# Gate logits from raw rows inside the FFN pipeline, and the tile table behind the opening of the second attention

### What is the reference?

```python
xn = _layernorm(x)                       # x: 32 x 256 x 128, 8192 tokens
x = x + _L0_attn_ref(xn, ...) + _L0_ffn_ref(xn, w_gate, w_up, w_down)   # FFN on FP4-quantized rows and weights
xn = _layernorm(x)
x = x + _L1_attn_ref(xn, ...) + _L1_ffn_ref(xn, wg, bg, Wgate, Wup, Wdown)

def _layernorm(x, eps=1e-05):
    m = jnp.mean(x, axis=-1, keepdims=True)
    v = jnp.var(x, axis=-1, keepdims=True)
    return (x - m) / jnp.sqrt(v + eps)

def _L1_ffn_ref(x, wg, bg, Wgate, Wup, Wdown):     # 8 experts, two for each token
    xf = x.reshape(-1, d)
    logits = xf @ wg.T + bg
    vals, idx = jax.lax.top_k(logits, 2)
    masked = jnp.full_like(logits, -jnp.inf).at[rows, idx].set(vals)
    weights = jax.nn.softmax(masked, axis=-1)
    for e in range(8):
        g = xf @ Wgate[e].T
        u = xf @ Wup[e].T
        out = out + (g * jax.nn.sigmoid(g) * u) @ Wdown[e].T * weights[:, e:e + 1]
```

### What was edited?

The gate weights are loaded at the kernel's start and their mean over the 128 inputs is taken off, so that raw rows give the logits up to rstd and the bias. In the FFN pipeline TensorE also turns the raw rows of a batch that has been added and statistics taken, beside the quantized rows of a later batch; ScalarE copies both in one instruction; TensorE multiplies them by `wgt` behind the down projection and leaves the raw logits in free columns of PSUM. Its FFN loop is unrolled. The route block takes the logits from PSUM with four products and one bias add; ScalarE writes the normalised rows to `y`, one instruction a tile; the preparation of the distances moves behind the mask; a base is added before the ranks' prefix sum, with a sign turned in `tri`. The table's computation moves to VectorE's opening of the second attention, in two halves, and the first expert loads and the pad scatters wait for it.

```diff
@@ -257,6 +259,9 @@
 
                 sp.dma_start(w_lr[:, :], w_lr_t).then_inc(lr_loaded, 16)
                 sp.dma_start(att_sb[:, :], att).then_inc(lr_loaded, 16)
+                for dst, src in ((wgt[:, :], wg_t), (bgb[:, :], bg.broadcast_to((P, NE))),
+                                 (dd[:, :], distance_decay.broadcast_to((P, 1)))):
+                    sp.dma_start(dst, src).then_inc(lr_loaded, 16)
                 load_xT(0)
                 load_x(0)
                 load_xT(1)
@@ -301,6 +306,7 @@
             @block.vector
             def _(dve):
                 dve.wait_ge(wm_ready, 1)
+                dve.tensor_tensor(wgt[:, :], wgt[:, :], bank[6][:, 2 * D:2 * D + NE], ALU.subtract)
                 dve.tensor_tensor(wc[:, :], w_lr[:, :], bank[6][:, 0:2 * D], ALU.subtract).then_inc(wc_ready, 1)
                 quant = fp4_steps(dve, w_nat[:, :], w_amax[:, :], w_scale[:, :], w_inv[:, :], wq_t1[:, :],
                                   wq_t2[:, :], w_nat[:, :], WC // BLK)
@@ -352,9 +358,10 @@
                                            att_sb[:, s * H0:(s + 1) * H0], start=True, stop=True)
                     mm.then_inc(scored, 1)
 
-                pe.wait_ge(lr_loaded, 32)
+                pe.wait_ge(lr_loaded, 80)
                 pe.wait_ge(consts_ready, 1)
-                pe.matmul(bank[6][:, 0:2 * D], part_of[:, :], w_lr[:, :], start=True, stop=True).then_inc(wm_ready, 1)
+                pe.matmul(bank[6][:, 0:2 * D], part_of[:, :], w_lr[:, :], start=True, stop=True)
+                pe.matmul(bank[6][:, 2 * D:2 * D + NE], part_of[:, :], wgt[:, :], start=True, stop=True).then_inc(wm_ready, 1)
                 pe.wait_ge(wc_ready, 1)
                 features(0)
                 for p in range(1, PR):
...
@@ -602,13 +609,16 @@
         xa, xs, xi = (sb0(f"f_{v}", [P, 2 * S // BLK]) for v in ("xa", "xs", "xi"))
         qa, qs, qi = (ring(f"f_{v}", HB // BLK) for v in ("qa", "qs", "qi"))
         hq, q1, q2, sg = (ring(f"f_{v}", HB) for v in ("hq", "q1", "q2", "sg"))
-        xqT, hqT = ring("f_xqT", S), ring("f_hqT", 2 * DC * P)
+        xqT, hqT = ring("f_xqT", 2 * S), ring("f_hqT", 2 * DC * P)
         ly = sb0("f_ly", [P, 2 * S])
         mr, mr2 = sb0("f_mr", [P, NT]), sb0("f_mr2", [P, NT])
         gate = banks[:, 0:2 * BANK].rearrange("p (k c) -> p k c", c=BANK)[:, :, 0:FI]
         up = banks[:, 2 * BANK:4 * BANK].rearrange("p (k c) -> p k c", c=BANK)[:, :, 0:FI]
         H_BANKS = banks[:, 4 * BANK:6 * BANK].rearrange("p (k c) -> p k c", c=BANK)
         D_BANK, X_BANK = bank[6], bank[7]
+        RAW = 5
+        LG_AT = DC * P
+        assert NP * 2 * NE <= BANK - S and NP * NE <= BANK - LG_AT
 
         fx_norm, fx_added, fx_sub, fx_quant = sem("f_x_norm"), sem("f_x_added"), sem("f_x_sub"), sem("f_x_quant")
         xqT_full, xqT_copied, gu_ready, silu_ready = sem("f_xqT_full"), sem("f_xqT_copied"), sem("f_gu_ready"), sem("f_silu")
@@ -804,8 +814,9 @@
                 def copy_xqT(b, j):
                     act.wait_ge(xqT_full, b + 1)
                     if at_least(b, 2):
-                        act.wait_ge(gu_ready, b - 1)
-                    act.activation(xqT[j][:, :], X_BANK[:, 0:S], ACT.Copy).then_inc(xqT_copied, 1)
+                        act.wait_ge(gu_ready, b - 1 if at_most(b, NB) else NB)
+                    lo, hi = 0 if at_most(b, NB - 1) else S, 2 * S if at_least(b, RAW) else S
+                    act.activation(xqT[j][:, lo:hi], X_BANK[:, lo:hi], ACT.Copy).then_inc(xqT_copied, 1)
 
                 def silu(b, j):
                     act.wait_ge(gu_ready, b + 1)
@@ -827,8 +838,7 @@
                         silu(b + 1, 1 - j)
                     if at_least(b, 1):
                         copy_hqT(b - 1, 1 - j)
-                    if at_most(b, NB - 4):
-                        copy_xqT(b + 3, 1 - j)
+                    copy_xqT(b + 3, 1 - j)
 
                 def body(i):
                     if at_most(i, NP - 3):
@@ -846,17 +856,37 @@
                 copy_xqT(2, 0)
                 pairs(act, body)
                 copy_hqT(NB - 1, 1)
+                act.wait_ge(xqT_full, NB + 4)
+                act.activation(xqT[1][:, :], X_BANK[:, :], ACT.Copy).then_inc(xqT_copied, 1)
                 ln_sqrt(act, var_ready, std_ready, 3)
 
             @block.tensor
             def _(pe):
+                def turn_raw(m, lo):
+                    pe.wait_ge(ffn_added, m + 1)
+                    for k in range(2):
+                        mm = pe.transpose(X_BANK[:, lo + k * P:lo + (k + 1) * P], x[:, bass.ds(m * S + k * D, D)], ident[:, :])
+                    return mm
+
                 def turn_x(b, p, j):
-                    pe.wait_ge(fx_quant, p + 1)
+                    if at_most(b, NB - 1):
+                        pe.wait_ge(fx_quant, p + 1)
                     if at_least(b, 1):
                         pe.wait_ge(xqT_copied, b)
+                    if at_most(b, NB - 1):
+                        for k in range(2):
+                            mm = pe.transpose(X_BANK[:, k * P:(k + 1) * P], xq[:, j * S + k * D:j * S + (k + 1) * D], ident[:, :])
+                    if at_least(b, RAW):
+                        mm = turn_raw(b - RAW, S)
+                    mm.then_inc(xqT_full, 1)
+
+                def logits(pm, jm, src):
+
                     for k in range(2):
-                        mm = pe.transpose(X_BANK[:, k * P:(k + 1) * P], xq[:, j * S + k * D:j * S + (k + 1) * D], ident[:, :])
-                    mm.then_inc(xqT_full, 1)
+                        o = D_BANK[:, bass.ds(S + (pm * 2 + k) * NE, NE)] if jm == 0 else \
+                            bank[4 + k][:, bass.ds(LG_AT + pm * NE, NE)]
+                        mm = pe.matmul(o, src[:, k * P:(k + 1) * P], wgt[:, :], start=True, stop=True)
+                    return mm
 
                 def gate_up(b, j):
                     pe.wait_ge(xqT_copied, b + 1)
@@ -879,7 +909,7 @@
                                               ident[:, :])
                     mm.then_inc(hqT_full, 1)
 
-                def down(b, j):
+                def down(b, j, pm=None):
                     pe.wait_ge(hqT_copied, b + 1)
                     if at_least(b, 1):
                         pe.wait_ge(ffn_added, b)
@@ -889,17 +919,24 @@
                             o = (k * DC + c) * P
                             mm = pe.matmul(D_BANK[:, k * D:(k + 1) * D], hqT[j][0:m, o:o + P], wdn[0:m, c * D:(c + 1) * D],
                                            start=(c == 0), stop=(c == DC - 1))
-                    mm.then_inc(ffn_ready, 1)
+                    if pm is None:
+                        mm.then_inc(ffn_ready, 1)
+                        return
+                    if j == 0:
+                        mm.then_inc(ffn_ready, 1)
+                    pe.wait_ge(xqT_copied, b + RAW)
+                    mm = logits(pm, 1 - j, xqT[j][:, S:2 * S])
+                    if j == 1:
+                        mm.then_inc(ffn_ready, 1)
 
                 def step(b, p, j):
                     if at_most(b, NB - 2):
                         gate_up(b + 1, 1 - j)
                     if at_least(b, 1):
                         turn_h(b - 1, 1 - j)
-                    if at_most(b, NB - 4):
-                        turn_x(b + 3, p + 1 + j, 1 - j)
+                    turn_x(b + 3, p + 1 + j, 1 - j)
                     if at_least(b, 1):
-                        down(b - 1, 1 - j)
+                        down(b - 1, 1 - j, p - 1 if at_least(b, 2) else None)
 
                 def body(i):
                     step(i * 2, i, 0)
@@ -909,9 +946,16 @@
                 turn_x(1, 0, 1)
                 gate_up(0, 0)
                 turn_x(2, 1, 0)
-                pairs(pe, body)
+                for i in range(NP):
+                    body(i)
                 turn_h(NB - 1, 1)
                 down(NB - 1, 1)
+                pe.wait_ge(xqT_copied, NB + 3)
+                turn_raw(NB - 2, 0)
+                turn_raw(NB - 1, S).then_inc(xqT_full, 1)
+                pe.wait_ge(xqT_copied, NB + 4)
+                for jm in range(2):
+                    logits(NP - 1, jm, xqT[1][:, jm * S:(jm + 1) * S])
         l0.close()
 
 
...
-        DIST_AT, MASK_AT, GAP_AT = 9, 21, 22
+        MR_AT, MASK_AT, GAP_AT, DIST_AT = 1, 19, 20, 28
...
-                                 (wgt[:, :], wg_t), (bgb[:, :], bg.broadcast_to((P, NE))),
-                                 (dd[:, :], distance_decay.broadcast_to((P, 1)))):
...
-                sp.wait_ge(w1_loaded[0], 128)
+                sp.wait_ge(w1_loaded[0], 80)
...
@@ -1000,45 +1028,28 @@
                 pool.tensor_copy(y_tiles[:, 0:NT, D].bitcast(I32), row_id[:, :]).then_inc(zeroed, 1)
                 pool.tensor_copy(spare[:, :].rearrange("p (k w) -> p k w", w=RW)[:, :, D].bitcast(I32), spare_id[:, :])\
                     .then_inc(spare_made, 1)
-                pool.memset(tri[:, :], 1.0).then_inc(iotas, 1)
+                pool.memset(tri[:, :], 0.0).then_inc(iotas, 1)
```

(142 more changed lines are left out.)

32 lines of the change are left out of this document (3 added, 29 removed).

### What did one profiled run look like?

One profiled execution on the slowest core, in us unless ns is written; L12 is line 12 of the kernel. 1 busy time (PEld: TensorE's weight loads), 2 busy tenths in 40 slices (PEclk: granted clock), 3 DMA queues, 4 the chain that ended last, 5 costly groups with the idle time before them and its releaser, 6 DMA issues.

```text
span 1711.1 us, 40996 instructions
## 1 busy us (share of the span) xinstructions
PE 1403.1 (82%) x10969; PEld 1137.6 (66%) x10970; DVE 1237.0 (72%) x4038; ACT 720.6 (42%) x1408; POOL 888.9 (52%) x1235
## 2 busy tenths in 40 slices
PE   8893565666656178889999999999999999999976
PEld 5681344444456055558888888888888888888854
DVE  5547999999956667776777676777667677766767
ACT  2211333334223178884444444444444444444445
POOL 0001666666620476753565565566556556555645
PEclk9667888778855589989999999999999999999998
DMA  6000000000030254556555666556556656656676
GB/s 217 1 0 0 1 0 0 0 0 0 1 84 0 47 107 95 96 94 147 135 146 134 128 138 144 135 135 144 133 128 139 140 137 137 143 133 129 135 176 209
DMA packets 145859, 165.44 MB, mean 97 GB/s; under 512 B 16304, under 2 KB 95984, under 8 KB 145680
## 3 DMA queue, kind: packets, MB, share of 16 engines
q1 hardware_dynamic: 137040, 146.72, 38.0%
q0 software_dynamic: 8768, 18.11, 4.0%
HBM read 128.83 MB, written 35.94 MB: 96 GB/s over the span
## 4 chain that ended last, share of the span: by engine, by line
PE 41%; DVE 12%; issue 7%; ACT 2%; DMA 2%; DVEq 1%; POOL 1%; SPq 1%; POOLq 0%; ACTq 0%
PE bank L1463 13%; PE bank L1485 8%; PE bank L1495 7%; DVE sc L1767 5%; PE bank L1470 5%; PE bank L1527 4%; PE bank L1446 1%; PE bank L1442 1%; DVE yx L1724 1%; ACT pt L1591 1%; DVE hh L1685 1%; DVE at L1707 1%; POOL sc L1822 1%; ACT sc L1597 1%; DVE rmx L1767 1%
## 5 line engine op out<-in xcount | busy, mean ns | idle before, releaser
L1767 DVE CUSTOM_DVE_ANT_0 sc<-bank,decay 128x256 f32<-128x256 f32 x1024 | 388.4, 420 | 304.0 <-PE bank L1527 302.7
L1822 POOL TENSOR_SCALAR sc<-sc,rmx 128x256 f32<-128x256 f32 x768 | 385.2, 512 | 379.2 <-DVE rmx L1767 375.6
L1591 ACT ACTIVATE pt<-bank 128x512 f32<-128x512 f32 x512 | 304.7, 595 | 197.3 <-PE bank L1485 181.1
L1485 PE MATMUL bank<-ident,sc 128*128 128x128 f32 x2048 | 329.5, 280 | 20.9 <-POOL sc L1822 16.5
L1463 PE MATMUL bank<-yx,wst 128*128 128x128 f32 x2208 | 277.0, 279 | 31.5 <-DVE yx L1724 28.7
L1463 PEld LDWEIGHTS bank<-yx,wst 128*128 128x128 f32 x2208 | 257.1, 192 | 58.7 <-DVE yx L1723 43.6
L1485 PEld LDWEIGHTS bank<-ident,sc 128*128 128x128 f32 x2048 | 237.9, 142 | 62.9 <-issue 20.4
L1527 PE MATMUL bank<-kst,qst 96*128 96x256 bf16 x1024 | 200.5, 277 | 32.4 <-DMA kst<-qk_parts 17.0
L1586 ACT ACTIVATE hh<-bank 128x512 f32<-128x512 f32 x138 | 82.5, 598 | 246.4 <-PE bank L1463 246.4
L867 PE MATMUL bank<-wgu,f_xqT 128*128 128x352 f32 x256 | 114.5, 606 | 85.9 <-DVE f_hq L686 85.4
L1837 POOL DMA_INDIRECT moe_slot_rows<-yx,xr x138 | 149.3, 1082 | 28.1 <-issue 24.6
(11 more groups left out here) (273 smaller groups left out, 2201.9 us busy)
## 6 DMA issues: line engine op xcount, KB each, us to landing
wst<-in_w_gate_t_dram SPq DMA_DIRECT2D x141, 256.0 KB, 2.9
wst<-in_w_up_t_dram SPq DMA_DIRECT2D x141, 256.0 KB, 3.8
qk_parts<-qkp SPq DMA_DIRECT2D x32, 384.0 KB, 2.4
qst<-qk_parts SPq DMA_DIRECT2D x192, 64.0 KB
kst<-qk_parts SPq DMA_DIRECT2D x192, 64.0 KB
xr<-moe_x_rows SPq DMA_DIRECT2D x144, 65.0 KB, 2.8
xT<-in_h_t_dram SPq DMA_DIRECT2D x8, 512.0 KB, 8.5
y<-moe_slot_rows SPq DMA_DIRECT2D x8, 512.0 KB, 16.2
```

Of the source, the lines that this page charges most:

```text
L1485: mm = pe.transpose(T_BANK[u % 2][:, c * S + i * P:c * S + (i + 1) * P], sc[u % 4][:, i * S + c * P:i * S + (c + 1) * P], ident[:, :])
L1591: act.activation(pt[PT[u]][:, :], T_BANK[u % 2][:, :], ACT.Exp, scale=-1.0).then_inc(exped, 1)
L1767: ins = dve.tensor_tensor_reduce(sc[s % 4][:, i * S:(i + 1) * S], S_BANK[s % 2][:, i * S:(i + 1) * S], decay[:, i * S:(i + 1) * S], 1.0, - ...
L1822: pool.tensor_scalar(sc[s % 4][:, i * S:(i + 1) * S], sc[s % 4][:, i * S:(i + 1) * S], -1.0, rmx[:, q:q + 1], ALU.mult, ALU.add).then_inc( ...
```

### How fast was the old version?

| | |
|---|---|
| time, median of 3 (lowest to highest) | 1706.35 us (1706.29 to 1714.68) |
| profiled execution, its own time | 1712.89 us |
| its span in the trace | 1711.1 us |
| VectorE busy over the span | 1237.0 us (72%) |
| TensorE busy over the span | 1403.1 us (82%) |
| ScalarE, GpSimd busy over the span | 720.6 us (42%), 888.9 us (52%) |
| in the FFN, 130 to 420 us: TensorE, VectorE, ScalarE, GpSimd busy | 166.94, 263.17, 92.89, 166.79 us of 290.00 |

### What was predicted before the run?

The prediction took the chain through VectorE in the route block between the FFN and second attention as the bound, with ScalarE ending the block after the change. Sum: 1706.35 - 51.6 + 1.8 + 2.0 = 1658.5 us, range 1649 to 1669.

### What happened to the run time?

Faster: a run takes 2.6% less time than it did.

The changed kernel takes 1662.62 us, median of 4 runs (1662.16 to 1663.97), against 1707.31 us before (1706.29 to 1714.68): 44.7 us less, a ratio of 0.9737 with a 95% interval of 0.9708 to 0.9766. The profiled span went from 1711.1 to 1662.2 us, 48.9 us less.

What follows compares the result with a forecast made beforehand.

Steps and rivals of the forecast that it cites:

- The main term: Route block between FFN and second attention: its end moves from 574.1 to 522.5 us, saving 51.6 us.
- the start: Kernel start: three more loads issued ahead of the first xT give back about 1.8 us.
- ScalarE sets the block's end: Route block: ScalarE's 64 normalised tiles, two halves of 13 us, end near 522.5 us, VectorE near 520.
- The wait for GpSimd's sixth constant: Route block: VectorE's bias add waits for this constant, 4.3 us behind the block's start, until about 496.6 us.
- The table is free in the opening: Second attention's opening: the table needs about 9 us, fits VectorE's 14.8 us idle before first scores, costs nothing.
- The FFN: FFN: added transposes and logits mostly fit; 2 us for short steps at its end, route block starts about 2 us later.
- the feared 1.7 us a batch: FFN's closed loop, strongest opposing case: 1.7 us longer in each of 32 batches, giving 54 us back, ending at 1712 us.

### Why was the prediction right, and which term it lacked?

The forecast was 1658.5 us (1649 to 1669), 47.8 us less than before; measured were 1662.6 us, 44.7 us less. The main term held; the start was mis-sized, one term was missing, and part of the closeness is luck.

**The main cause.** The route block normalised and turned the rows and formed the gate logits from them in a loop of its own, 49.4 us. With the logits formed inside the FFN pipeline, the normalised rows written by ScalarE beside VectorE's chain, and the table moved into the opening of the second attention, the stretch from the FFN's last statistics to the second attention went from 87.9 to 34.2 us. The forecast was 51.6 us off the path; the trace shows 53.7. The share of the two parts is shown by undoing one: with the table alone put back this stretch grew by 7.5 us, and with the table alone moved in the kernel before it shrank by 9.0 us. So some 45 us of the stretch are the logits' and 7.5 to 9.0 the table's. In time, the table alone moved gives a ratio of 0.9954 (0.9931 to 0.9977) and the whole change 0.9737 (0.9708 to 0.9766), so most of the 44.7 us is the logits'. No run moves the logits alone.

**ScalarE sets the block's end.** Forecast: 64 normalised tiles in two halves of 13 us end behind VectorE's slots. Right: two halves of 12.4 us, ScalarE ended 1.6 us behind VectorE. The table put back costs 7.5 us and not 9.0 for that reason.

**The wait for GpSimd's sixth constant.** Forecast: the bias add starts 4.3 us behind the block's start. Right: 4.4 us (487.40 to 491.78), of which VectorE idled 3.23.

**The table is free in the opening.** Right for the opening: it ended 4.7 us ahead of the first scores. But an earlier second attention need not give its time on. With the table alone moved, the first expert batch took 43.0 us in place of 37.9, with TensorE waiting 3.4 us for rows that GpSimd had to scatter first (0.8 us before), so of the 9.0 us some 3 were left behind it in that profile.

**The FFN.** Forecast: 2 us at its start-up and end for added transposes and logits, and the next block 2 us later. The trace has 1.3 us over the 32 batches and 0.85 us at its end (last reciprocal 3.04 us behind the last statistics, 2.19 before), since the last copy stood ahead of the square root's table load of 1.28 us. TensorE's added transposes and logits found room, so the feared 1.7 us a batch, 54 us in all, did not come. The added work and TensorE's written-out loop come together here; no run separates them.

**The start: mis-sized.** Forecast 1.8 us for three more loads; the first feature matmul starts 3.5 us later, because the last small load also gates the first matmul. With the change, then the first feature matmul before and with the change:

```profile
7.00 1.22 PE L363 MATMUL bank<-w_lr,part_of 128*128 128x256 f32 x2 [7.00 <-DMA dd<-in_distance_decay_dram]
```

```profile
5.52 5.57 PE L342 MATMUL bank<-xT,wc 128*128 128x512 f32 x8 [1.21 <-DMA xT<-in_h_t_dram]
```

```profile
9.04 1.22 PE L348 MATMUL bank<-xT,wc 128*128 128x512 f32 x1 [0.58 <-DVE wc L310]
```

**The term that was lacking.** The sum took everything behind the first scores as unchanged. It is not: the seven batches ahead of the expert tiles take 179.3 us in place of 170.7, from two gaps of 2.75 and 2.90 us in which VectorE waited for nothing in the profile while an instruction load was under way, with TensorE at half clock behind each (granted 0.50 and 0.52 over the 7 us that follow). The change left VectorE's program ahead of the loop over these batches shorter by 48 instructions, 685 in place of 733, and that ahead of the expert batches' loop too, 1098 in place of 1146. That this length and not the work decides is shown twice. With the table put back into the route block (680 and 1093 instructions) the expert batches had 20 more such gaps, 913.1 us for 23 intervals and 1723.4 us in all; five one-column writes, well under 1 us of work, took them away (863.7 us, 1678.3 us in all). And fifty such writes behind the table, 1.00 us of work, brought the stretch from 179.3 to 169.3 us. Writing out the loop over these batches did so too (170.6 us). In time these cures gave less: 1659.1 us with the fifty writes and 1666.7 us with the loop written out, against 1662.6 us. With the fifty writes the first expert batch took 4.0 us more, TensorE waiting for scattered rows; with the loop written out TensorE had a gap of 4.32 us of its own further on. The Trainium skill, Runtime: NRT & Kernel Launch, section "Instruction fetch mechanics", says that a taken branch whose target lies outside the instruction window of two pages forces a DMA load before the engine can go on. The trace agrees as far as it goes: the gaps come with packets on the instruction queue (in the seven batches 17 with the change, 6 before and 7 with the fifty writes; in the 23 intervals behind 60 with the table put back and 10 with the change). Packets alone are no sign: with the loop written out there are 12 in the seven batches and VectorE has no gap. The pages themselves no run here shows. So it is measured that the length decides; how it does so is argued.

**How the terms add.** On the profile: -53.7 (route), +8.6 (gaps), +3.5 (start), +1.3 (FFN) make -40.3 us; the two profiled executions differ by 48.9 us and the medians by 44.7. The rest lies in the first attention, which the change touches only at its start: from the first feature matmul to the first ctx_m, its masked result on VectorE, it took 110.5 us before and 101.6 us with the change, 8.9 us less. No run shows that the change causes this, and kernels whose start is the same differ by as much, so it is taken for chance: the first ctx_m came at 116.0 and 108.3 us in two profiled kernels with the old start, and at 110.7, 110.8, 110.8, 119.7 and 119.8 us in five with the new one. The sum was close partly because two terms that it had wrong, 8.6 us of gaps and what the first attention gave in the runs compared, went against each other. Whether the start's 3.5 us are lost in time stays open: with the loads issued late they came back at the start, but TensorE then waited 4.15 us for the same loads at 28.4 us, and that kernel took 1678.3 us.

### What carries over to other kernels?

Work that forms its own loop between two blocks can be worth nearly its whole length once its engines have idle time in the block ahead: read that block's busy share and the last wait of the loop. A chain of small VectorE steps can go into the next block's opening wait if the wait is longer than the chain; then look at what else that block waits for, here GpSimd's scatters, as it may take part of the gain. A change in the number of instructions ahead of a long loop can cost or give several microseconds a pass, as it did here: look for "issue" gaps at one line, once a pass, and for packets on the instruction queue, and try a few tiny writes ahead of the loop before the blame goes to the change itself.

### What did the runs show of the hardware?

Five one-column writes ahead of a loop moved a kernel by 45 us (1723.4 to 1678.3 us), since the gaps recurred in ten passes of the loop: about 5.2 us a pass, of which 4.1 us were gaps of VectorE.

TensorE's first spell at full clock (2.4 GHz) ends at different times in the same code. Windows of the change (window us, length, busy us of PE, PEld, DVE, ACT and POOL, granted clock, DMA share, GB/s):

```profile
40.00:80.00 40.00, 33.22 (x190) 24.77 (x188) 30.28 (x58) 12.82 (x16) 3.52 (x1) 0.87 0.00 1
20.00:69.00 49.00, 47.80 (x279) 34.92 (x278) 38.28 (x94) 15.16 (x16) 0.00 (x0) 1.00 0.28 93
```

and with the table put back, whose first attention is the same code:

```profile
40.00:80.00 40.00, 39.16 (x171) 29.02 (x171) 23.43 (x43) 9.71 (x10) 0.03 (x1) 0.71 0.00 0
20.00:56.00 36.00, 35.47 (x204) 25.56 (x203) 27.83 (x84) 11.77 (x13) 0.00 (x0) 1.00 0.39 127
```

TensorE fell to the lower level (1.2 GHz) at about 70 us in the first and at about 57 us in the second, after it had been busy 47.80 of 49 us and 35.47 of 36 us; the first attention of the second was 9.1 us longer (first ctx_m at 119.8 against 110.7 us). What picks the one or the other no run here shows.
